# One block for attention and mixing, with waits per engine at the handover, and reciprocals of sums in eight pieces

**Profiler page.** How to read it: one execution, slowest core, us unless ns; L and a number is a source line. 1 busy time by engine, 2 the same in 40 slices (tenths; PEclk the granted TensorE clock), 3 DMA queues, 4 the chain that set the end, 5 groups by cost and what they waited for, 6 DMA issues and landing times. The chain is left out here.

```text
span 1154.3 us, 22163 instructions
## 1 busy us (share of the span) xinstructions
PE 1064.9 (92%) x8566; PEld 582.3 (50%) x8566; DVE 1002.0 (87%) x1469; ACT 808.4 (70%) x1654; POOL 244.3 (21%) x345
## 2 busy tenths in 40 slices
PE   5997799999999999999999998997899998799995
PEld 4885233333333333333333333334667766688984
DVE  7776999999999999999999999943499998569887
ACT  4452288888888888888888887873568687343443
POOL 6423300000000000000000000102254333665643
PEclk9898599999999999999999999998899998899997
DMA  8595304414422440442244040211134325634321
GB/s 271 152 316 192 56 13 75 67 25 63 67 48 41 75 65 24 65 67 48 41 75 67 26 68 20 84 53 38 63 111 141 116 79 162 195 85 134 102 74 55
DMA packets 87332, 101.55 MB, mean 88 GB/s; under 512 B 21884, under 2 KB 57212, under 8 KB 87228
## 3 DMA queue, kind: packets, MB, share of 16 engines
q1 hardware_dynamic: 86396, 98.56, 35.8%
q10 hardware_dynamic: 832, 1.58, 0.4%
HBM read 55.09 MB, written 43.88 MB: 86 GB/s over the span
## 5 line engine op out<-in xcount | busy, mean ns | idle before, releaser
L663 ACT ACTIVATE prob<-ps_s 128x512 f32<-128x512 f32 x1024 | 555.8, 597 | 124.5 <-PE ps_s L758 107.6
L684 DVE TENSOR_REDUCE maxes<-ps_m 128x2 f32<-128x1024 f32 x512 | 606.7, 1217 | 18.1 <-PE ps_m L747 14.7
L770 PE MATMUL ps_o<-prob,v_ones 128*32 128x256 f32 x4096 | 327.9, 392 | 7.7 <-issue 7.3
L758 PE MATMUL ps_s<-q_stack,k_stack 64*128 64x512 f32 x1024 | 260.5, 499 | 0.0
L747 PE MATMUL ps_m<-k_stack,q_stack 62*128 62x512 f32 x1024 | 219.4, 422 | 17.9 <-DVE maxes L684 14.2
L758 PEld LDWEIGHTS ps_s<-q_stack,k_stack 64*128 64x128 f32 x1024 | 99.0, 184 | 211.3 <-ACT prob L663 187.6
L770 PEld LDWEIGHTS ps_o<-prob,v_ones 128*32 128x32 f32 x4096 | 81.7, 108 | 192.1 <-issue 102.7
L622 POOL COPY v_ones<-v_all 128x512 f32<-128x512 f32 x16 | 9.8, 614 | 530.1 <-PE ps_o L770 530.1
L747 PEld LDWEIGHTS ps_m<-k_stack,q_stack 62*128 62x128 f32 x1024 | 101.1, 192 | 35.2 <-DVE maxes L684 27.8
L405 ACT ACTIVATE p_parts<-ps_qk,cols 128x512 fp32r<-128x512 f32 x32 | 22.0, 687 | 39.2 <-PE ps_qk L450 33.2
L1385 PE MATMUL p_p<-p_hT,w_p 128*128 128x512 f32 x96 | 44.4, 613 | 2.6 <-ACT p_hT L1150 2.6
(11 more groups left out here) (301 smaller groups left out, 1534.7 us busy)
## 6 DMA issues: line engine op xcount, KB each, us to landing
qk_parts<-p_parts SPq DMA_DIRECT2D x32, 512.0 KB, 7.4
q_stack<-qk_parts SPq DMA_DIRECT2D x96, 128.0 KB, 4.7
k_stack<-qk_parts SPq DMA_DIRECT2D x96, 128.0 KB, 7.7
oT<-o_sb SPq DMA_DIRECT2D x32, 256.0 KB, 4.1
x_all<-in_x_dram SPq DMA_DIRECT2D x8, 512.0 KB, 9.9
heads<-oT SPq DMA_DIRECT2D x16, 256.0 KB
inverse<-inverse_sums SPq DMA_DIRECT2D x16, 256.0 KB
out_dram<-x_all SPq DMA_DIRECT2D x7, 512.0 KB, 3.7
```

What stands on the lines that cost most here:

```text
L663: act.activation(prob[at % P_RING][:, h], ps_s[:, (GH * at + h) % S_RING], ACT.Exp, scale=HD ** -0.5).then_inc(exp_done, 1)
L684: dve.tensor_reduce(maxes[:, i // 2, i % 2], ps_m[:, i % M_PAIRS], AX.X, ALU.max).then_inc(m_taken, 1)
L758: pe.matmul(ps_s[:, (GH * (UNITS * slot + KT * qc + kt) + h) % S_RING], r32(k_st[slot][rows, pair, kt * P:(kt + 1) * P]), r32(q_st[slot][r ...
L770: ins = pe.matmul(ps_o[32 * h:32 * h + 32, queries], v_st[slot][:, kt, h], prob[(UNITS * slot + KT * qc + kt) % P_RING][:, h, queries], st ...
```

**Starting point.**

| what | value |
|---|---|
| median of 3 runs | 1157.17 us (1152.81 to 1157.96) |
| the profiled execution's own time | 1156.36 us |
| its span in the profile | 1154.3 us |
| mean granted TensorE clock | 0.962 |
| TensorE matmul busy | 1064.9 us, 92% |
| VectorE busy | 1002.0 us, 87% |
| ScalarE busy | 808.4 us, 70% |
| GpSimd busy | 244.3 us, 21% |

**Computes.**

```python
x = x + attn(layernorm(x))                 # 16 heads of 16, softmax over 1024 keys
def attn(x):                               # inside: its own layernorm, qkv, residual
    attn = softmax(einsum('bhqd,bhkd->bhqk', q, k) / sqrt(16))
    out = einsum('bhqk,bhkd->bhqd', attn, v)
    return residual + out @ w_out + b_out
x = x + ffn(layernorm(x))                  # x @ ternary(weight).T * scale
x = x + memory(layernorm(x))               # projections, gates, a scan in chunks of 128, retrieval
x = x + ffn(layernorm(x))
```

**Patch.** The reciprocals of the sums, on VectorE, go from two pieces of 256 columns (one behind each half of group 14) to eight pieces of 64 columns, one behind every fourth reduction inside the halves. The attention's streams become functions that run in the same block as the mixing. In place of the barrier each engine waits by semaphore at the handover: TensorE for the reads of its accumulators, the others also for the last products and divided heads, and all but TensorE and SyncE's own list for the stored outputs (SyncE has waited for them already at the end of its attention stream). The starting increments of five semaphores move from VectorE to TensorE. The attention's semaphores are now held to the end of the program.

```diff
+        rows_lowered = sem("zT_lo")
+        def products_done(eng):
+            eng.wait_ge(pv_done, UNITS * NG + 2)
+        def accumulators_read(eng):
+            eng.wait_ge(o_taken, QC * NG)
+            eng.wait_ge(rows_lowered, 1)
+        def heads_done(eng):
+            eng.wait_ge(heads["divided"], 3)
+        def outputs_stored(eng):
+            for out_q in o_out:
+                eng.wait_ge(out_q, 16 * NG)
...
-                    sp.wait_ge(inverted, 2)
+                    sp.wait_ge(inverted, 8)
...
+            def invert(part):
+                dve.wait_ge(sums_in, 16)
+                at = slice(part * CHUNK // 8, (part + 1) * CHUNK // 8)
+                dve.reciprocal(sums[:, at], sums[:, at]).then_inc(inverted, 1)
             def maxima(g, qc):
...
                     dve.tensor_reduce(maxes[:, i // 2, i % 2], ps_m[:, i % M_PAIRS], AX.X, ALU.max).then_inc(m_taken, 1)
+                    if g == NG - 2 and i % 4 == 1:
+                        invert(4 * qc + i // 4)
...
-            def invert(k):
-                dve.wait_ge(sums_in, 16)
-                at = slice(k * CHUNK // 2, (k + 1) * CHUNK // 2)
-                dve.reciprocal(sums[:, at], sums[:, at]).then_inc(inverted, 1)
...
                         maxima(3 * it + u, qc)
-                        if 3 * it + u == NG - 2:
-                            invert(qc)
...
     def on_vector(dve, first_a, first_errors, first_gradients):
...
-        dve.sem_inc(x1_ready, 2)
-        for sem_z in (var_z, z_ready, zT_ready, zTlo_ready):
-            dve.sem_inc(sem_z, 1)
...
     def on_tensor(pe, first_keys, first_errors, first_backward):
         pe.sem_inc(w_ready, 2)
         pe.sem_inc(zT_turned, 1)
+        pe.sem_inc(x1_ready, 2)
+        for sem_z in (var_z, z_ready, zT_ready, zTlo_ready):
+            pe.sem_inc(sem_z, 1)
...
         @block.sync
+            attention.on_sync(sp)
+            attention.products_done(sp)
+            attention.accumulators_read(sp)
+            attention.heads_done(sp)
...
         @block.gpsimd
+            attention.on_gpsimd(pool)
+            attention.products_done(pool)
+            attention.accumulators_read(pool)
+            attention.heads_done(pool)
+            attention.outputs_stored(pool)
...
         @block.vector
+            attention.on_vector(dve)
+            attention.products_done(dve)
+            attention.accumulators_read(dve)
+            attention.heads_done(dve)
+            attention.outputs_stored(dve)
             then.on_vector(dve)
         @block.tensor
+            attention.on_tensor(pe)
+            attention.accumulators_read(pe)
             then.on_tensor(pe)
```

More of the change, by code:

```diff
@@ L516, in divide_heads, with attend @@
     pool.tensor_tensor(o[:], o[:], heads["inverse"][n % 2][:], ALU.mult).then_inc(heads["divided"], 1)
-def attend(nc, rows, const, x_all, qk_parts, stacks, v_all, oT, inverse, heads, rows_1):
+Attend = namedtuple("Attend", "on_sync on_gpsimd on_scalar on_vector on_tensor products_done accumulators_read heads_done outputs_stored")
+def attend(nc, rows, const, x_all, qk_parts, stacks, v_all, oT, inverse, heads, rows_1, held):
     with ExitStack() as ctx:
@@ L528, in sem @@
         def sem(name):
-            return ctx.enter_context(nc.semaphore("p2_" + name))
+            return held.enter_context(nc.semaphore("p2_" + name))
         q_st, k_st, stack_in = stacks["q"], stacks["k"], stacks["loaded"]
@@ L561, in attend, with on_sync @@
         EXPS, UNITS = GH * QC * KT, QC * KT
-        block = ctx.enter_context(nc.Block())
-        @block.sync
-        def _(sp):
+        rows_lowered = sem("zT_lo")
[9 more added lines that the diff above has]
+                eng.wait_ge(out_q, 16 * NG)
+        def on_sync(sp):
             def place_max(g, slot, qc):
@@ L615, in _, with on_gpsimd @@
                 sp.wait_ge(s, 16 * NG)
-        @block.gpsimd
-        def _(pool):
+        def on_gpsimd(pool):
             def place_v(g, slot, first=False):
@@ L644, in _, with on_scalar @@
             pool.wait_ge(heads["divided"], 2)
-        @block.scalar
-        def _(act):
+        def on_scalar(act):
             act.sem_inc(exp_done, S_RING)
@@ L674, in _, with on_vector @@
             take_o(NG - 1, 1)
-        @block.vector
-        def _(dve):
+        def on_vector(dve):
             steps = Steps(dve, own)
+            def invert(part):
+                dve.wait_ge(sums_in, 16)
+                at = slice(part * CHUNK // 8, (part + 1) * CHUNK // 8)
+                dve.reciprocal(sums[:, at], sums[:, at]).then_inc(inverted, 1)
             def maxima(g, qc):
@@ L734, in _, with on_tensor @@
             dve.wait_ge(zT_ready, 1)
-            dve.scalar_tensor_tensor(out=r32(zT_lo[:]), in0=ps_m[:, 0], scalar=scale, in1=zT[:], op0=ALU.mult, op1=ALU.subtract)
-        @block.tensor
-        def _(pe):
+            dve.scalar_tensor_tensor(out=r32(zT_lo[:]), in0=ps_m[:, 0], scalar=scale, in1=zT[:], op0=ALU.mult, op1=ALU.subtract).then_inc(rows_lowered, 1)
+        def on_tensor(pe):
             pe.sem_inc(pv_done, 2)
@@ L839, in _ @@
                 weigh(NG - 1, 0, QC - 1, KT - 1, half)
+        return Attend(on_sync, on_gpsimd, on_scalar, on_vector, on_tensor, products_done, accumulators_read, heads_done, outputs_stored)
 HALF = 64
@@ L2121, in remember, with mix_and_remember @@
     return Remember(on_sync, on_gpsimd, on_scalar, on_vector, on_tensor)
-def mix_and_remember(nc, const, cols, rows, w, oT, inverse, heads, rows_1, x_all, gate_all, mem, out):
+def mix_and_remember(nc, attention, const, cols, rows, w, oT, inverse, heads, rows_1, x_all, gate_all, mem, out):
     with ExitStack() as ctx:
@@ L2153, in _ @@
         def _(act):
+            attention.on_scalar(act)
+            attention.products_done(act)
+            attention.accumulators_read(act)
+            attention.heads_done(act)
+            attention.outputs_stored(act)
             then.on_scalar(act)
@@ L2192, in build @@
             stacks = {k: [attention.enter_context(nc.sbuf_tensor(f"{k}_stack{i}", [P, HP, T], F32)) for i in range(SLOTS)] for k in "qk"}
-            stacks["loaded"] = [attention.enter_context(nc.semaphore(f"stack{i}_loaded")) for i in range(SLOTS)]
+            stacks["loaded"] = [ctx.enter_context(nc.semaphore(f"stack{i}_loaded")) for i in range(SLOTS)]
             project(nc, cols, rows, const, t, qk_parts, stacks, v_all, x_all, heads, rows_1)
-            attend(nc, rows, const, x_all, qk_parts, stacks, v_all, oT, inverse, heads, rows_1)
+            attention_stage = attend(nc, rows, const, x_all, qk_parts, stacks, v_all, oT, inverse, heads, rows_1, ctx)
         mem = {"kv": dram("m_kv", (P, TOK)), "aqb": dram("m_aqb", (P, TOK)), "C": dram("m_C", (P, TOK)), "G": dram("m_G", (P, TOK)),
@@ L2198, in build @@
         gate_all = sb("gate_all", [P, NT, C])
-        mix_and_remember(nc, const, cols, rows, t, oT, inverse, heads, rows_1, x_all, gate_all, mem, out.rearrange("b t c -> (b t) c"))
+        mix_and_remember(nc, attention_stage, const, cols, rows, t, oT, inverse, heads, rows_1, x_all, gate_all, mem, out.rearrange("b t c -> (b t) c"))
 _OUTS = [((B, T, C), "float32")]
```

**Outcome.** New time over old: 0.9952, so close to no change.

| what | before | after |
|---|---|---|
| median of 20 runs | 1157.35 us (1152.81 to 1162.35) | 1151.9 us (1146.09 to 1156.47) |
| ratio of the times, 95% interval | | 0.9952 (0.9937 to 0.9966) |
| profiled execution, its span | 1156.36 us, 1154.3 us | 1148.12 us, 1146.1 us |
| mean granted clock | 0.962 | 0.964 |

The change is faster by 0.5%, 5.45 us between the medians. The two profiled executions lie 8.2 us apart, more than the medians, so the profile places the gain, and the timed runs size it.

The account below looks back on a forecast made before the run. The prediction took VectorE, beside ScalarE, to set the pace through attention. From 1157.2 us it took off 2.9 us for the handover and 1.0 us for the reciprocals, giving 1153.3 us, range 1148.8 to 1157.3.

Parts of the forecast that it names:

- 2.9 us from the handover: From attention to mixing: TensorE no longer waits for the last store, starts earlier, and the shift carries through; 2.9 us off.
- 1.0 us from the reciprocals: Between halves of a group: the long TensorE stall and its clock drop go; 1 us off, bounds 0 to 2.5.
- VectorE has hardly any slack to hide them: In attention: VectorE idled only 18.1 us before its row maxima, so the reciprocal pieces' time stays.
- all 3.6 us of them: VectorE's eight reciprocal pieces of 64 columns: about 0.45 us each, 3.6 us in all, not hidden.
- one clock drop: After TensorE's 1.44 us stall behind the second reciprocal: granted clock 0.66, about 1.7 us of lost work in 5 us.
- TensorE starting 2.4 us earlier: At the handover: first product of the mixing near 793.5 instead of 795.88, waiting only for the accumulator read and VectorE's result.
- a gain of 3 us or slightly more: At the handover, if the shorter pause also keeps TensorE's clock up: VectorE starts at 795.1, gaining 3 us or slightly more.
- six and 0.5 us: At the handover: TensorE issues six semaphore increments itself, taking about 0.5 us.
- The way in which the time might have risen: Eight pieces empty both buffers, four bring 1.7 us clock drops: 6.8 us more, 1161.6 us; slower by over 0.5%: chance 0.06.

**Why the prediction was right in its total and wrong in its parts.**

I had forecast 1153.3 us, with 2.9 us from the handover and 1.0 us from the reciprocals; 1151.9 us was measured, 5.45 us under the median of before. The total held, inside the range of 1148.8 to 1157.3 us, but partly by luck: the part that I took as small was worth more than the whole forecast gain of 3.9 us, and the part that I took as large can't be seen in the times.

**The main cause is the reciprocals' place between the reductions.** With the eight pieces alone, old blocks and barrier kept, the time was 1152.64 us against 1159.57 us, ratio 0.9952 (0.9932 to 0.9972): the whole change's own ratio. With the new handover alone it was 1157.78 us against the same 1159.57 us, ratio 0.999 (0.9967 to 1.0013). The profiles have the reason: a half of a group with four pieces takes 20.55 us and a plain one 20.24 us, while a half with a large reciprocal at its start takes 21.8 us where TensorE's clock holds and 23.3 us where it falls.

**The step that failed: "VectorE has hardly any slack to hide them".** I read VectorE as the pace of the attention beside ScalarE, from 606.7 us of reductions and only 18.1 us of recorded idle time. TensorE is the pace: in the plain halves both others wait for it. Where VectorE is behind, its reductions follow each other in 1.12 us (four between two pieces, from 697.62 to 702.08 us), while later in a plain half, once it has caught up, TensorE hands it two per 2.48 us. The reductions' mean record of 1.217 us thus holds some waiting that doesn't appear as idle time. A plain half of 20.22 us less sixteen reductions at 1.12 us and the four short steps and gaps behind them (0.78 us, from 714.70 to 715.48) leaves 1.5 us of slack. Four pieces of 0.46 us each need 1.84 us, which leaves 0.34 us over, and a half with four pieces did take 20.55 us. I had let all 3.6 us of them stay.

**The stall and the clock drop were the right mechanism, and I sized them too small.** I took 1.0 us off for them. A large reciprocal between two halves follows VectorE's four short steps, both score buffers are full, and TensorE stood 1.44 us. I counted one clock drop, as the profile of before had one. With the handover alone, and again with four pieces in a row at the old place, the profile had a drop behind both reciprocals: the halves took 23.3 us each, 3.1 us above a plain one, 6.2 us for two. With the row of small pieces the time was 1155.79 us against 1159.57 us, ratio 0.9981 (0.9961 to 1.0). So the term of 1.0 us was mis-sized: the profiles of before and after differ by 4.46 us over four halves (0.5 us of it from a collision with GpSimd, below), and the pieces alone saved 0.28% to 0.68% of the time, 3.2 to 7.9 us. With a drop behind both reciprocals the saving is 6.2 us less the 0.7 us that the pieces cost, about 5.5 us, an estimate that fits the measured ratio; with one drop, as I counted, it is about 4.0 us. How often both drops come in the kernel before, no run shows.

**The handover happened as forecast in the trace, but isn't seen in the times.** I had TensorE starting 2.4 us earlier and a gain of 3 us or slightly more if its clock stayed up. In the profiles it started 1.93 us earlier (1.65 us behind the start of the last accumulator read, 3.58 before), the clock stayed at 2.4 GHz, and the first copy of transposed rows came 4.06 us sooner. The missing half microsecond is TensorE's own semaphore increments, which I took as six and 0.5 us: it issued seven, 0.15 us apart, and its first product started 1.05 us behind the end of that read, where I had 0.6 us. The wait filled with useless products showed that 2 us of it are the clock: 12.06 us from the first product to that copy, against 14.03 us with the same wait unfilled. But the new handover alone moved the time by 0.1%, within an interval from 0.33% faster to 0.13% slower, and making TensorE wait for the last store again, which restores the old stretch of 17.83 us, left the ratio at 0.9922 (0.9896 to 0.9948, four executions). The handover's worth in time stays open: the interval for it alone reaches from a loss of 1.5 us to a gain of 3.8 us. The profiles, one for each kernel, say that later stretches take back a part. From the last accumulator read to the end of the span it was 362.0 us before and 363.1 us with the eight pieces alone; with the new handover it was 357.3 us (the whole change), 359.4 us (the handover alone), 359.2 us (with four pieces in a row) and 361.3 us (with GpSimd's second division held back, where the clock fell behind the short pause). Stretches at half clock further on lie at other places in each of them, and I take them as the reason; no run tests it.

**The way in which the time might have risen, four more clock drops from eight small pieces, didn't come.** With the eight pieces alone, and with the whole change, there was no window under full clock between 640 and 780 us.

**One thing I did not look for.** The quicker halves bring VectorE's short steps to where GpSimd divides the heads. In two of the four profiles that have the pieces spread out and GpSimd as it was, a step of 0.18 us then took 2.2 to 2.3 us, TensorE ran dry, its clock fell, and about 3.5 us were gone; in the profile of the whole change the same step started 0.06 us before GpSimd and escaped. In the kernel before, the collision cost 0.5 us (another of the short steps took 0.72 us instead of 0.19). With the division held behind the transpose the time was 1149.13 us against 1158.24 us, ratio 0.9919 (0.9898 to 0.9939), with the six executions inside 4.6 us where the 20 of the whole change spread over 10.4 us. Six executions would spread less than twenty anyway, so that is in line with a lost 3.5 us in part of the executions, not proof of it.

**What to carry to other kernels.**

Here the work of an engine beside the bottleneck was cheapest between its regular instructions, in pieces of 0.46 us; the same work in one lump at a boundary drained the buffers, and the clock drop behind the stall doubled its price (3.1 us instead of 1.6). Judge that slack by how fast the instructions follow each other when the engine is behind, not by recorded idle time. And measure the parts of a change apart: here the part that shows best in the handover's trace isn't the one that the times reward.

**What the runs showed of the hardware.**

A stall of TensorE of 1.44 us was followed by a granted clock of 0.69 over the next 5 us in one profile and by full clock at the same place in another: 23.3 and 21.82 us for the same half. A pause of 1.7 us at the handover was followed by full clock in three profiles and by 0.66 over 5 us in a fourth, 13.6 and 14.75 us to the same copy. Full clock and half clock are the only levels that the long stretches show (1.00, and 0.50 from 796 to 801 us in the kernel before); the values between are those of windows that hold a change.

VectorE's short step with two inputs in SBUF (the maxima and their rounded negatives) waited for the end of a GpSimd instruction that reads SBUF, 2.23 us instead of 0.18, while reductions out of PSUM kept their pace: the first two of a half lasted until the next start 1.09 and 1.13 us beside such a division (from 735.72 us in the kernel after) and 1.10 and 1.13 us without one (from 739.21 us in the kernel before). The Trainium skill, SBUF — State Buffer, section "Who interferes with whom", says that a VectorE instruction with two SBUF inputs contends with a GpSimd instruction that reads SBUF, and that a reduction on trn2 never does. These traces agree on both.

A reciprocal of 64 columns held VectorE for 0.46 us and one of 256 columns for 1.63 us, start to next start. Four of 64 columns in a row took 1.74 us and one of 256 columns 1.71 us, so cutting it in four added next to nothing (0.03 us). On TensorE, a semaphore increment in its instruction stream took 0.15 us, seven of them in a row from 789.42 us in the kernel after.
